# A key tile ahead of the query code, and scan products from PSUM, in a two-layer vision tower

## The chip, the cores and the metric

One core of a Trainium2 chip runs the whole program in one launch. The metric is the device time of an execution in microseconds; less is better. The engines are named as the profile has them: PE is TensorE (PEld its weight loads), DVE is VectorE, ACT is ScalarE, POOL is GpSimd, SP is SyncE, which here only issues DMAs. TensorE writes PSUM, eight banks of 512 float32 numbers in each of 128 partitions; VectorE and ScalarE read PSUM and SBUF.

## The reference, cut to what matters

Sixteen images become 37 tokens each (592 in all, 256 wide). Two layers follow, each with a mixer and a mixture of experts. The change touches two places. The first is the preparation of layer 0's attention: a shared code for keys and values, a code for queries, content parts of both, and rotary parts (16 heads, 32 wide each):

```python
kv_c = x @ W_kv
kv_c = kv_c * jax.lax.rsqrt(jnp.mean(kv_c * kv_c, axis=-1, keepdims=True) + EPS) * g_kv
q_c = x @ W_q
k_content = heads(kv_c @ W_kdec, HEAD_DIM)
v = heads(kv_c @ W_vdec, HEAD_DIM)
q_content = heads(q_c @ W_qdec, HEAD_DIM)
k_rope = _apply_rope(heads(x @ W_krope, ROPE_DIM), cos, sin)
q_rope = _apply_rope(heads(q_c @ W_qrope, ROPE_DIM), cos, sin)
scores = jnp.einsum('bhqd,bhkd->bhqk', q, k) * scale      # then mask, softmax, times v, times W_o
```

The second is the mixer of layer 1, a state-space recurrence over the tokens of an image with 16 states n for each of 256 channels:

```python
dA = dtt[:, :, None] * A
barA = jnp.exp(dA)
inp_term = jnp.einsum('bdn,bn,bd->bn', dA, bt, ut)
h = barA * h + inp_term[:, None, :]
y = jnp.einsum('bdn,bn->bd', h, ct) + Dp * ut
```

## The kernel before, in words

It is written by hand: each engine has its own queue of instructions in program order, and semaphores (`wait_ge`, `then_inc`) tie the queues together. An instruction that waits holds all that is queued behind it on its engine. Channels or features lie on the 128 partitions, the 592 tokens along the free dimension, split in two halves of 296 where a matmul's output must fit a bank. A float32 matmul appears as two records in the trace.

*Attention's preparation.* TensorE makes the five token tiles of the key-value code (`kvq_mm` 1 to 5), then the query code from `wq` (four matmuls, eight records), then the transposes of the normalised key-value code. VectorE copies the query code to SBUF (`qc`), ScalarE the transposed key-value code (`kvn`). TensorE then makes twelve tiles in a fixed order through four pairs of banks: eight rotary tiles (`ROPE_TILE`; query and key by turns; a query tile is two matmuls from `wqa`, a key tile four from `wkar` and the normalised tokens `xT`) and four content tiles (query and key, `CONTENT_TILE`). For each rotary tile VectorE makes two products with the tables (line 1079) and turns one by a shuffle (line 1091); GpSimd adds the two (line 589), VectorE itself those of the last. ScalarE copies the content tiles to `qk` (lines 749, 752). Then TensorE writes the masks for the first group of three images (line 1749), and adds the scores of four head quads m (line 1757); three V products (`make_v`, line 1785) stand between them, the last scores behind all three. ScalarE copies the first V (`keep_v`, line 760) and makes the exponentials (line 781), each with a bias from VectorE's maximum (line 1105).

*The scan.* For each state n and each half c of the channels VectorE runs one `tensor_tensor_scan` over all tokens (line 1384): decays `barA`, made by ScalarE four ahead (line 882), times the running state, plus the input row, which TensorE has broadcast over the partitions into a PSUM pair (lines 2053, 2054; even n in banks 0 and 1, odd n in 2 and 3). States go to `hs`, a ring of three n. Each is multiplied with a row `cb` that DMAs broadcast from DRAM: the upper half's products are GpSimd's (line 670), the lower half's GpSimd's for n in `BY_POOL` (line 665) and VectorE's otherwise (line 1390: n = 3, 7, 11, 14, 15). TensorE adds each product to banks 4 to 7 by a matmul with the identity (line 2034), three to four n behind the scans. Its order for n from 4 on:

```python
add_low(n - 4)
add_up(n - 4)
pe.wait_ge(scanned, 2 * n - 2)
broadcast(2 * (n % 2), inp3, n, ib_mm)
```

Behind broadcast 15 it adds what is left, and then transposes the sums into token rows (line 2047), on which VectorE takes the statistics of the next layer norm.

Of the kernel before, what the change touches and what calls it, by code (L numbers as in the profile page):

```python
# [20 lines left out]
T = 37  # L21
# [71 lines left out]
def vit_tower(nc, A, out):  # L93
    ctx = ExitStack()
    with ctx:
# [215 lines left out]
        rope_turned = sem("rope_turned")  # L311
        v_mm, v_ready, pool_zeroed = sem("v_mm"), sem("v_ready"), sem("pool_zeroed")
# [59 lines left out]
        BY_POOL = (0, 1, 2, 4, 5, 6, 8, 9, 10, 12, 13)  # L372
# [58 lines left out]
        def _(sp):  # L431
# [14 lines left out]
            for dst, name in ((wqa, "wqa"), (wqb, "wqb"), (w0flat[:, 2304:2304 + 2 * T + 2], "ropeq"), (wkar, "wkar")):  # L446
                sp.dma_start(dst, A[name]).then_inc(attn2_in, 16)
# [13 lines left out]
            sp.wait_ge(rope_mm, 12)  # L461
# [121 lines left out]
        def _(pool):  # L583
# [3 lines left out]
            for k in range(7):  # L587
                pool.wait_ge(rope_turned, 2 * k + 2)
                nc.gpsimd.tensor_tensor(qk[:, k % 2, k // 2, 0, :], rt[:, k % 4, 0, :], rt[:, k % 4, 1, :],  # L589
                                        ALU.add).then_inc(rope_done, 1)  # L590
# [68 lines left out]
            for n in range(NS - 1):  # L659
# [7 lines left out]
                pool.wait_ge(scanned, 2 * n + 2)  # L667
# [37 lines left out]
        def _(act):  # L705
# [22 lines left out]
            for t in range(NTILE):  # L728
                act.wait_ge(kvq_mm, t + 1)
                nc.scalar.activation(kvsq[:, t, :], PS[:, KV_BANK[t], 0:R_KV], ACT.Square,  # L730
                                     accum_out=ssq[:, t:t + 1]).then_inc(sq_rms_ready, 1)
# [3 lines left out]
            for t in range(NTILE):  # L735
                nc.scalar.activation(kvrow[:, t, :], PS[:, KV_BANK[t], 0:R_KV], ACT.Copy,
                                     scale=rrms[:, t:t + 1]).then_inc(kvrow_kvn_ready, 1)
# [3 lines left out]
            act.wait_ge(attn2_in, 4 * 16)  # L741
            for p in range(2):
                for side in range(2):
                    tile = CONTENT_TILE[p] + side
                    act.wait_ge(rope_mm, tile + 1)
                    src = PS[:, 2 * (tile % 4):2 * (tile % 4) + 2, 0:HALF]
# [128 lines left out]
            for n in range(NS):  # L875
                for c in range(2):
                    k = 2 * n + c
# [97 lines left out]
        def _(dve):  # L975
# [99 lines left out]
            dve.wait_ge(attn2_in, 4 * 16)  # L1075

            def rope_product(k, j):
                bank = 2 * (ROPE_TILE[k] % 4)
# [3 lines left out]
                    (ropet if k % 2 else ropeq)[:, j, :].unsqueeze(1).unsqueeze(1).broadcast_to([P, 2, 8, T]), ALU.mult)  # L1082

            for k in range(8):
                dve.wait_ge(rope_mm, ROPE_TILE[k] + 1)
# [288 lines left out]
            IB = [PS[:, 2 * q:2 + 2 * q, :].rearrange("p b n -> p (b n)")[:, 0:NT] for q in range(2)]  # L1374
            for n in range(1, NS):
                dve.wait_ge(ib_mm, n + 2)
                for c in range(2):
                    k = 2 * n + c
                    dve.wait_ge(barA_ready, k + 1)
                    if n >= STATES and c:  # L1380
                        dve.wait_ge(hcp_ready, n - STATES + 1)
                    elif n >= STATES:
                        low_product(dve, n - STATES)
                    nc.vector.tensor_tensor_scan(hs[:, n % STATES, c, :], barA[:, k % BA, :], IB[n % 2], 0.0, ALU.mult, ALU.add).then_inc(scanned, 1)  # L1384
                    if n not in BY_POOL and c == (n < NS - 1):
                        rows_landed(dve, n)
                        dve.wait_ge(scanned, 2 * n + 1)
                        if n >= 3:
                            dve.wait_ge(hc_used, n - 2)
                        nc.vector.tensor_tensor(hc[:, n % 3, :], hs[:, n % STATES, 0, :], cb[:, n % CROWS, :],  # L1390
                                                ALU.mult).then_inc(hc_ready, 1)
            dve.wait_ge(scanned, 2 * NS)
            dve.wait_ge(upper_used, NS - 3)
            for x in (slice(c0, c0 + width) for c0, width in YT_PARTS):
                nc.vector.tensor_tensor(hc[:, 3 + (NS - 1) % 3, x], hs[:, (NS - 1) % STATES, 1, x], cb[:, (NS - 1) % CROWS, x],
# [257 lines left out]
        def _(pe):  # L1653
# [44 lines left out]
            for t in range(NTILE):  # L1698
                if t == 2:
                    transpose_xn(0, (NTILE - 1,))  # L1700
                if t in (0, NTILE - 1):
                    need_xT(0, t // (NTILE - 1))
                for c in range(2):
                    last = mm(PS[:, KV_BANK[t], 0:R_KV], xT[:, c, t * P:(t + 1) * P], wkv[:, c, :], start=c == 0, stop=c == 1)
                last.then_inc(kvq_mm, 1)
            for n in range(2):
                for c in range(2):
                    last = mm(PS[:, 2 + n, 0:HALF], wq[:, c, :], xT[:, c, half(n)], start=c == 0, stop=c == 1)
            last.then_inc(kvq_mm, 1)
            for t in range(NTILE):  # L1710
                pe.wait_ge(kvrow_kvn_ready, t + 1)
                last = nc.tensor.transpose(PS[0:R_KV, 4 + t // 4, (t % 4) * P:(t % 4 + 1) * P], kvrow[:, t, :], ident[:, :])
            last.then_inc(kvq_mm, 1)
            pe.wait_ge(rrms_qc_ready, 2)
            pe.wait_ge(attn2_in, 4 * 16)
            pe.wait_ge(dve_zeroed, 3)
# [694 lines left out]
```

## Time and profile before

| | us |
|---|---|
| median of three runs | 404.78 |
| their lowest and highest | 403.87, 405.51 |
| the profiled execution | 403.67 |
| its span in the trace | 402.0 |
| TensorE busy | 379.5 (94%) |
| VectorE busy | 249.6 (62%) |
| GpSimd busy | 148.8 (37%) |
| ScalarE busy | 145.6 (36%) |

The mean granted TensorE clock is 0.996 of full speed. Busy shares are means over some twenty stages; which engine sets the pace differs from stage to stage. In a row of the timeline the numbers are the start (us from the span's start) and the length in us, then engine, line, operation, output and inputs, shapes, and after x the number of instructions that the row merges; in brackets stands the idle time before it and what ended it.

### The profile page before, as it was taken

How to read it: one execution, taken by the hardware profiler on the slowest of the kernel's cores; microseconds unless marked ns; L12 is line 12 of the kernel's file. 1: busy time of each engine (PE TensorE's matmuls, PEld its weight loads, DVE VectorE, ACT ScalarE, POOL GpSimd, SP SyncE). 2: the span in 40 equal slices, each digit the busy share in tenths (PEclk: the TensorE clock that was granted, in tenths of full speed). 3: DMA queues.
4: the chain of work that ended last, by engine and by line, in shares of the span. 5: the costliest groups of instructions: out<-in, count | busy, mean ns of one | idle time of the engine just before them, and what ended most of it. 6: DMA issues, size and time to landing. Idle time of an engine off the chain costs nothing. (4 is left out here: it accounts for less than half of the span.)

```text
span 402.0 us, 8240 instructions
## 1 busy us (share of the span) xinstructions
PE 379.5 (94%) x2711; PEld 297.2 (74%) x2711; DVE 249.6 (62%) x637; ACT 145.6 (36%) x367; POOL 148.8 (37%) x123
## 2 busy tenths in 40 slices
PE   8989979879999999999999999969999999999994
PEld 5767647667789999999886476546666787788863
DVE  1749777856961122221356999997879765666546
ACT  1051377884421111122207965551600133323310
POOL 3005435440047200100570189971000276755550
PEclk9999999999999999999999999999999999999998
DMA  7655492001059878784342143320104777977564
GB/s 242 219 151 183 108 377 95 2 3 62 2 159 391 312 272 292 265 278 144 97 129 91 50 156 118 110 78 2 61 4 121 241 209 200 260 201 188 99 155 132
DMA packets 32464, 62.88 MB, mean 156 GB/s; under 512 B 6606, under 2 KB 20285, under 8 KB 30125
## 3 DMA queue, kind: packets, MB, share of 16 engines
q1 hardware_dynamic: 26861, 51.14, 38.6%
q0 software_dynamic: 5280, 11.03, 11.8%
q8 instruction: 19, 0.31, 0.3%
q10 hardware_dynamic: 288, 0.26, 0.2%
q14 instruction: 16, 0.13, 0.1%
HBM read 49.80 MB, written 12.63 MB: 155 GB/s over the span
## 5 line engine op out<-in xcount | busy, mean ns | idle before, releaser
L2124 PE MATMUL PS<-xT,w1s 128*128 128x384 f32 (+2 forms) x192 | 53.0, 417 | 0.0
L2124 PEld LDWEIGHTS PS<-xT,w1s 128*128 128x128 f32 x192 | 33.1, 190 | 12.1 <-issue 0.4
L679 POOL DMA_INDIRECT scratch<-xg,idx_nxt x18 | 17.9, 995 | 60.2 <-DVE idx_nxt L1556 39.6
L1384 DVE TENSOR_TENSOR_SCAN scratch<-scratch,PS 128x592 f32<-128x592 f32 x30 | 38.9, 1360 | 0.0
L2034 PE MATMUL PS<-scratch,ident 128*128 128x384 f32 (+1 forms) x136 | 37.8, 422 | 0.7 <-POOL scratch L670 0.7
L1971 PE MATMUL PS<-scratch,w0dn 128*128 128x144 f32 (+1 forms) x256 | 37.0, 298 | 0.0
L1960 PE MATMUL PS<-scratch,w0up 128*128 128x144 f32 (+1 forms) x256 | 36.7, 296 | 0.0
L849 ACT ACTIVATE scratch<-PS 128x288 f32<-128x288 f32 (+1 forms) x32 | 13.8, 431 | 60.6 <-PE PS L1960 60.6
L1960 PEld LDWEIGHTS PS<-scratch,w0up 128*128 128x128 f32 x256 | 34.7, 190 | 0.2 <-DVE scratch L1266 0.2
L1971 PEld LDWEIGHTS PS<-scratch,w0dn 128*128 128x128 f32 x256 | 34.7, 190 | 0.2
L2034 PEld LDWEIGHTS PS<-scratch,ident 128*128 128x128 f32 x136 | 24.1, 190 | 11.9 <-POOL scratch L670 1.0
L1289 DVE COPY scratch<-PS 128x144 f32<-128x144 f32 (+1 forms) x16 | 5.1, 320 | 41.6 <-PE PS L1971 41.6
L882 ACT ACTIVATE scratch<-scratch,a_neg 128x576 f32<-128x576 f32 x32 | 24.5, 774 | 17.4 <-DVE scratch L1384 17.4
L698 POOL DMA_INDIRECT acc<-scratch,idx_cur x16 | 27.4, 1710 | 9.1 <-POOLq L674 6.7
L2143 PE MATMUL PS<-w1s,scratch 128*128 128x256 f32 (+1 forms) x116 | 29.5, 384 | 0.9 <-DVE scratch L1419 0.7
L919 ACT ACTIVATE scratch<-PS 128x384 f32<-128x384 f32 (+2 forms) x24 | 10.1, 419 | 50.4 <-PE PS L2124 50.4
L596 POOL TENSOR_TENSOR scratch<-scratch,rsum 111x888 f32<-111x888 f32 (+1 forms) x12 | 18.1, 1505 | 24.1 <-DVE rsum L1123 24.1
L1437 DVE SCALAR_TENSOR_TENSOR h<-PS,gates,h 128x256 f32<-128x256 f32 (+1 forms) x48 | 21.3, 479 | 7.2 <-PE PS L2143 6.8
L625 POOL DMA_DIRECT2D scratch<-by_expert x8 | 5.2, 653 | 50.6 <-PE PS L1920 45.6
L2143 PEld LDWEIGHTS PS<-w1s,scratch 128*128 128x128 f32 (+1 forms) x116 | 20.1, 186 | 4.8 <-issue 1.1
L670 POOL TENSOR_TENSOR scratch<-scratch 128x592 f32<-128x592 f32 x15 | 22.5, 1512 | 0.7 <-issue 0.7
L589 POOL TENSOR_TENSOR scratch<-scratch 128x592 f32<-128x592 f32 x7 | 10.1, 1445 | 32.9 <-DVE scratch L1091 32.9
(346 smaller groups left out, 745.3 us busy)
## 6 DMA issues: line engine op xcount, KB each, us to landing
w0dn<-in_w0dn SPq DMA_DIRECT2D x9, 1024.0 KB, 6.3
w0up<-in_w0up SPq DMA_DIRECT2D x9, 1024.0 KB, 6.5
w0dn<-in_w SPq DMA_DIRECT2D x16, 384.0 KB, 3.8
scratch<-rows_c SPq DMA_DIRECT2D x14, 296.0 KB, 3.3
w1s<-in_w SPq DMA_DIRECT2D x14, 256.0 KB, 3.2
by_expert<-zeros SPq DMA_DIRECT2D x1, 1920.0 KB, 11.5
w1s<-in_w SPq DMA_DIRECT2D x14, 128.0 KB, 3.8
w0up<-in_patchesT SPq DMA_DIRECT2D x6, 296.0 KB, 4.5
```

The lines of the kernel that those rows point to most:

```text
L596: nc.gpsimd.tensor_tensor(prob[0:rows, u % PROBS, :, 0:rows], prob[0:rows, u % PROBS, :, 0:rows], rsum[0:rows, g % 2, 8 * x:8 * x + 8].uns ...
L670: nc.gpsimd.tensor_tensor(hc[:, 3 + n % 3, :], hs[:, n % STATES, 1, :], cb[:, n % CROWS, :], ALU.mult).then_inc(hcp_ready, 1)
L679: nc.gpsimd.indirect_dma_start(xe1[:, half, q, :], None, xg, bass.IndirectOffsetOnAxis(ap=idx_nxt[:, q:q + 1], axis=0)).then_inc(xe1_in[q] ...
L698: nc.gpsimd.indirect_dma_start(acc[q], bass.IndirectOffsetOnAxis(ap=idx_cur[:, s, q:q + 1], axis=0), ysp[:, q, :], None, compute_op=ALU.ad ...
L882: nc.scalar.activation(barA[:, k % BA, :].rearrange("p (b t) -> p b t", b=B)[:, :, 1:T], dt[:, c, :].rearrange("p (b t) -> p b t", b=B)[:, ...
L1384: nc.vector.tensor_tensor_scan(hs[:, n % STATES, c, :], barA[:, k % BA, :], IB[n % 2], 0.0, ALU.mult, ALU.add).then_inc(scanned, 1)
L1437: done = nc.vector.scalar_tensor_tensor(h[0:ROWS[t], t, :], y, gate(t), h[0:ROWS[t], t, :], ALU.mult, ALU.add)
L1960: last = mm(PS[:, z, (f % 2) * width:(f % 2 + 1) * width], w0up[:, s, c, f * P:(f + 1) * P], xeT[:, s, c, 0:width], start=c == 0, stop=c == 1)
L1971: last = mm(PS[:, 4 + c, 0:width], w0dn[:, s, f, c * P:(c + 1) * P], hTi[:, f, s * TS:s * TS + width], start=f == 0, stop=f == FT0 - 1)
L2034: last = mm(PS[:, 4 + 2 * c + p, 0:width], ident[:, :], src[:, c0:c0 + width], start=start, stop=True, skip_group_check=True)
L2124: last = mm(PS[:, (2 * n if bank is None else bank) + j, 0:width], w1s[:, s, w:w + F1], xT[:, c, c0:c0 + width], start=c == 0, stop=c == 1)
L2143: done = mm(PS[0:ROWS[t], out_bank(x, grp, last), (t % 2) * D:(t % 2 + 1) * D], hT1[:, s, t * P:t * P + ROWS[t]], w1s[:, s, 4 * F1:4 * F1 ...
```

## The change

- SP issues `wkar` first of the rope loads, on a semaphore of its own (`pos_in`, which is free by then), and the three others in the order wqa, ropeq, wqb.
- The eight rotary tiles have a new order, `ROPE_OF`: key 0, query 0, query 1, key 1, key 2, query 2, query 3, key 3, with banks of their own. Key tile 0 comes ahead of the query code; the query code is written to banks 4 and 5, and ScalarE copies it in two halves in place of VectorE's one copy. The key-value transposes move to banks 0 and 1. The last content tile is now the last tile of all.
- The third quad's scores come ahead of the first V, and the last quad's ahead of the second and third V.
- In the scan, VectorE's own lower products are for n = 4, 9, 13, 15 (twelve n by GpSimd in place of eleven). For 4, 9 and 13 the upper half is scanned first; the lower half's states are then written over the input row in PSUM, and the product, which reads them there, is issued behind the first scan of the next n. TensorE's broadcast of n + 2 waits for that product. For n = 15 both halves are written to PSUM.

```diff
-        BY_POOL = (0, 1, 2, 4, 5, 6, 8, 9, 10, 12, 13)
+        BY_POOL = tuple(n for n in range(NS) if n not in (4, 9, 13, 15))
+        IB = [PS[:, 2 * q:2 + 2 * q, :].rearrange("p b n -> p (b n)")[:, 0:NT] for q in range(2)]
+        HALF_OF = [(0, 1) if n in BY_POOL or n == NS - 1 else (1, 0) for n in range(NS)]
...
             sp.wait_ge(embed_mm, NTILE)
-            for dst, name in ((wqa, "wqa"), (wqb, "wqb"), (w0flat[:, 2304:2304 + 2 * T + 2], "ropeq"), (wkar, "wkar")):
+            sp.dma_start(wkar, A["wkar"]).then_inc(wkar_in, 16)
+            for dst, name in ((wqa, "wqa"), (w0flat[:, 2304:2304 + 2 * T + 2], "ropeq"), (wqb, "wqb")):
                 sp.dma_start(dst, A[name]).then_inc(attn2_in, 16)
...
-            sp.wait_ge(rope_mm, 12)
+            sp.wait_ge(rope_mm, 8)
+            sp.wait_ge(content_mm, EMBEDDED + 4)
...
-        ROPE_TILE, CONTENT_TILE = (0, 1, 4, 5, 6, 7, 10, 11), (2, 8)
+        Q, K = 0, 1
+        ROPE_OF = ((K, 0), (Q, 0), (Q, 1), (K, 1), (K, 2), (Q, 2), (Q, 3), (K, 3))
+        ROPE_BANK, CONTENT_BANK = (2, 6, 4, 2, 6, 4, 6, 4), (0, 2, 0, 2)
-        KV_BANK = (0, 6, 7, 5, 1)
+        KV_AT = ((0, 0), (6, 0), (7, 0), (1, 0), (0, R_KV))
-        V_BANK = (4, 5, 7)
+        V_BANK = (7, 4, 5)
...
(GpSimd)
-                pool.wait_ge(scanned, 2 * n + 2)
+                pool.wait_ge(scanned, 2 * n + 1 + HALF_OF[n].index(1))
...
(ScalarE)
-            act.wait_ge(kvq_mm, NTILE + 2)
-            nc.scalar.activation(kvn[0:R_KV, :], PS[0:R_KV, 4:6, :].rearrange("p b n -> p (b n)")[:, 0:NT], ACT.Copy,
+            for n in range(2):
+                act.wait_ge(kvq_mm, NTILE + 1 + n)
+                nc.scalar.copy(qc[:, half(n)], PS[:, 4 + n, 0:HALF]).then_inc(rrms_qc_ready, 1)
+            act.wait_ge(kvq_mm, NTILE + 3)
+            nc.scalar.activation(kvn[0:R_KV, :], PS[0:R_KV, 0:2, :].rearrange("p b n -> p (b n)")[:, 0:NT], ACT.Copy,
...
(VectorE)
-            dve.wait_ge(kvq_mm, NTILE + 1)
-            nc.vector.tensor_copy(qc.rearrange("p (b n) -> p b n", b=2), PS[:, 2:4, 0:HALF]).then_inc(rrms_qc_ready, 1)
...
+            def own_product(n, scans):
+                rows_landed(dve, n)
+                dve.wait_ge(scanned, scans)
+                dve.wait_ge(hc_used, n - 2)
+                nc.vector.tensor_tensor(hc[:, n % 3, :], IB[n % 2 if n < NS - 1 else 0], cb[:, n % CROWS, :],
+                                        ALU.mult).then_inc(hc_ready, 1)
...
-                    nc.vector.tensor_tensor_scan(hs[:, n % STATES, c, :], barA[:, k % BA, :], IB[n % 2], 0.0, ALU.mult, ALU.add).then_inc(scanned, 1)
-                    if n not in BY_POOL and c == (n < NS - 1):
-                        rows_landed(dve, n)
-                        dve.wait_ge(scanned, 2 * n + 1)
...
-                        nc.vector.tensor_tensor(hc[:, n % 3, :], hs[:, n % STATES, 0, :], cb[:, n % CROWS, :],
-                                                ALU.mult).then_inc(hc_ready, 1)
+                    if n == NS - 1:
+                        to = IB[c]
+                        dve.wait_ge(scanned, k)
+                    elif n in BY_POOL or c:
+                        to = hs[:, n % STATES, c, :]
...
+                    else:
+                        to = IB[n % 2]
+                    nc.vector.tensor_tensor_scan(to, barA[:, k % BA, :], IB[n % 2], 0.0, ALU.mult, ALU.add).then_inc(scanned, 1)
+                    if at == 0 and n - 1 > 0 and n - 1 not in BY_POOL:
+                        own_product(n - 1, 2 * n)
+                    if at == 0 and n == NS - 1:
+                        own_product(n, 2 * n + 1)
...
(TensorE: rotary and content tiles)
+            pe.wait_ge(wkar_in, WKAR_IN)
+            rope_tile(0)
+            for n in range(2):
+                for c in range(2):
+                    last = mm(PS[:, 4 + n, 0:HALF], wq[:, c, :], xT[:, c, half(n)], start=c == 0, stop=c == 1)
+                last.then_inc(kvq_mm, 1)
+            pe.wait_ge(kvrow_kvn_ready, NTILE)
+            for t in range(NTILE):
+                last = nc.tensor.transpose(PS[0:R_KV, t // 4, (t % 4) * P:(t % 4 + 1) * P], kvrow[:, t, :], ident[:, :])
+            last.then_inc(kvq_mm, 1)
+            pe.wait_ge(attn2_in, 3 * 16)
+            pe.wait_ge(rrms_qc_ready, 1 + 2)
+            rope_tile(1)
+            rope_tile(2)
+            pe.wait_ge(rope_read, 1)
+            rope_tile(3)
+            pe.wait_ge(kvrow_kvn_ready, NTILE + 1)
+            content_tile(0)
+            pe.wait_ge(rope_read, 2)
+            rope_tile(4)
+            pe.wait_ge(rope_read, 3)
+            rope_tile(5)
+            pe.wait_ge(rope_read, 4)
+            pe.wait_ge(dve_zeroed, 3)
+            content_tile(1)
+            pe.wait_ge(kvrow_kvn_ready, CONTENT_READ + 1)
+            content_tile(2)
+            pe.wait_ge(rope_read, 5)
+            rope_tile(6)
+            pe.wait_ge(rope_read, 6)
+            rope_tile(7)
+            pe.wait_ge(kvrow_kvn_ready, CONTENT_READ + 2)
+            content_tile(3)
...
(TensorE: scores and V)
+            pe.wait_ge(rope_done, 6)
+            scores_of(0, 2)
             pe.wait_ge(rope_read, 7)
             make_v(0)
-            pe.wait_ge(rope_done, 6)
-            scores_of(0, 2)
+            pe.wait_ge(rope_done, 7)
+            pe.wait_ge(rope_turned, 17)
+            scores_of(0, 3).then_inc(s_mm, 1)
             make_v(1)
             pe.wait_ge(rope_read, 8)
             make_v(2)
-            pe.wait_ge(rope_done, 7)
-            pe.wait_ge(rope_turned, 17)
-            scores_of(0, 3).then_inc(s_mm, 1)
...
(TensorE: scan)
                 pe.wait_ge(scanned, 2 * n - 2)
-                broadcast(2 * (n % 2), inp3, n, ib_mm)
+                if n - 2 not in BY_POOL:
+                    low_product(pe, n - 2)
+                broadcast(inp3, n)
```

## Rows read from the trace of the kernel before

**Rows 1.** Timeline of VectorE in the scan: scans and lower products.

```profile
238.18 1.10 DVE L1390 TENSOR_TENSOR scratch<-scratch 128x592 f32<-128x592 f32 x1
...
239.21 10.32 DVE L1384 TENSOR_TENSOR_SCAN scratch<-scratch,PS 128x592 f32<-128x592 f32 x8
...
249.45 1.56 DVE L1390 TENSOR_TENSOR scratch<-scratch 128x592 f32<-128x592 f32 x1
...
261.18 3.00 DVE L1390 TENSOR_TENSOR scratch<-scratch 128x592 f32<-128x592 f32 x1
...
264.09 7.76 DVE L1384 TENSOR_TENSOR_SCAN scratch<-scratch,PS 128x592 f32<-128x592 f32 x6
...
271.78 0.74 DVE L1390 TENSOR_TENSOR scratch<-scratch 128x592 f32<-128x592 f32 x1
```

**Rows 2.** Timeline of GpSimd: a rotary addition, and products in the scan.

```profile
32.20 1.44 POOL L589 TENSOR_TENSOR scratch<-scratch 128x592 f32<-128x592 f32 x1 [28.43 <-DVE scratch L1091]
...
232.99 1.45 POOL L665 TENSOR_TENSOR scratch<-scratch 128x592 f32<-128x592 f32 x1 [1.11 <-issue]
...
260.66 2.88 POOL L670 TENSOR_TENSOR scratch<-scratch 128x592 f32<-128x592 f32 x2
```

**Rows 3.** Timeline of VectorE: rotary products k = 1, 2 and 7.

```profile
32.01 1.44 DVE L1079 TENSOR_TENSOR scratch<-PS,ropet 128x592 f32<-128x592 f32 x2
...
34.80 1.46 DVE L1079 TENSOR_TENSOR scratch<-PS,w0up 128x592 f32<-128x592 f32 x2 [0.60 <-PE PS L1719]
...
45.18 1.44 DVE L1079 TENSOR_TENSOR scratch<-PS,ropet 128x592 f32<-128x592 f32 x2
```

**Rows 4.** Timeline of TensorE in the scan: broadcasts 4 and 15, the additions.

```profile
238.55 0.38 PE L2053 MATMUL PS<-inp,sel 96*128 96x512 bf16 x1
...
238.77 0.20 PE L2054 MATMUL PS<-inp,sel 96*128 96x80 bf16 x1
...
269.36 0.39 PE L2053 MATMUL PS<-inp,sel 96*128 96x512 bf16 x1
...
269.62 8.38 PE L2034 MATMUL PS<-scratch,ident 128*128 128x384 f32 x32
```

**Rows 5.** Timeline of TensorE: masks, first V, later V, last scores.

```profile
44.62 0.92 PE L1749 MATMUL PS<-maskb,identb 111*111 111x444 bf16 x4
...
46.44 1.12 PE L1785 MATMUL PS<-wvdec,scratch 128*111 128x256 f32 x4
...
48.08 2.10 PE L1785 MATMUL PS<-wvdec,scratch 128*111 128x256 f32 x8
...
50.11 0.66 PE L1757 MATMUL PS<-scratch 32*111 32x111 f32 x16
```

**Rows 6.** Timeline of ScalarE: first V copy, table load, first exponential.

```profile
47.65 0.65 ACT L760 COPY scratch<-PS 111x256 f32<-111x256 f32 x2 [4.92 <-PE PS L1785]
...
48.32 1.28 ACT L781 ACT_TABLE_LOAD   x1
...
51.48 0.35 ACT L781 ACTIVATE scratch<-PS,mx 111x111 f32<-111x111 f32 x1 [1.89 <-DVE mx L1105]
```

**Rows 7.** Timeline: first rope load's issue, query code, first query and key tiles.

```profile
18.30 0.33 SPq L447 DMA_DIRECT2D w0up<-in_wqa  x1
...
25.44 2.21 PE L1708 MATMUL PS<-xT,wq 128*128 128x296 f32 x8
...
28.52 1.26 PE L1719 MATMUL PS<-scratch,w0up 128*128 128x296 f32 x4 [0.32 <-DVE scratch L1073]
...
29.62 2.16 PE L1723 MATMUL PS<-xT,w0up 128*128 128x296 f32 x8
```

**Rows 8.** DMA issues from 15 to 60 us: size, us to landing.

```profile
w0up<-in_wkar SPq DMA_DIRECT2D x1, 512.0 KB, 4.5
```

**Rows 9.** Timeline of ScalarE: a table load and the function behind it.

```profile
214.75 1.28 ACT L862 ACT_TABLE_LOAD   x1
...
216.04 0.23 ACT L862 ACTIVATE a_neg<-a_log 128x32 f32<-128x32 f32 x1
```

More of the change, by code:

```diff
@@ L875, in _ @@
             for n in range(NS):
-                for c in range(2):
-                    k = 2 * n + c
+                for at, c in enumerate(HALF_OF[n]):
+                    k = 2 * n + at
                     if k >= BA:
@@ L1702, in _ @@
                     need_xT(0, t // (NTILE - 1))
+                if t == NTILE - 1:
+                    pe.wait_ge(sq_rms_ready, 1)
                 for c in range(2):
-                    last = mm(PS[:, KV_BANK[t], 0:R_KV], xT[:, c, t * P:(t + 1) * P], wkv[:, c, :], start=c == 0, stop=c == 1)
+                    last = mm(kv_of(t), xT[:, c, t * P:(t + 1) * P], wkv[:, c, :], start=c == 0, stop=c == 1)
                 last.then_inc(kvq_mm, 1)
[L1706 to L1716, printed above, removed]
             def q_rope(bank, n, m):
@@ L1730, in k_content, with rope_tile @@
                 return mm(PS[:, bank + n, 0:HALF], wkac[:, p, :], kvn[:, half(n)], start=True, stop=True)
-            made = {ROPE_TILE[k]: ((q_rope, k_rope)[k % 2], k // 2) for k in range(8)}
-            made |= {CONTENT_TILE[p] + side: ((q_content, k_content)[side], p) for p in range(2) for side in range(2)}
-            for tile in range(12):
-                if tile == CONTENT_TILE[0]:
-                    pe.wait_ge(kvrow_kvn_ready, NTILE + 1)
-                if tile - 4 in ROPE_TILE:
-                    pe.wait_ge(rope_read, ROPE_TILE.index(tile - 4) + 1)
-                elif tile >= 4:
-                    pe.wait_ge(kvrow_kvn_ready, CONTENT_READ + tile - 5)
-                product, at = made[tile]
+            def rope_tile(k):
+                side, m = ROPE_OF[k]
@@ L1742, in _, with content_tile @@
                 for n in range(2):
-                    last = product(2 * (tile % 4), n, at)
+                    last = (q_rope, k_rope)[side](ROPE_BANK[k], n, m)
                 last.then_inc(rope_mm, 1)
+            def content_tile(i):
+                for n in range(2):
+                    last = (q_content, k_content)[i % 2](CONTENT_BANK[i], n, i // 2)
+                last.then_inc(content_mm, 1)
+            pe.wait_ge(wkar_in, WKAR_IN)
+            rope_tile(0)
+            for n in range(2):
+                for c in range(2):
+                    last = mm(PS[:, 4 + n, 0:HALF], wq[:, c, :], xT[:, c, half(n)], start=c == 0, stop=c == 1)
+                last.then_inc(kvq_mm, 1)
@@ L2049, in y_rows, with broadcast @@
                 return last
-            def broadcast(bank, row, n, done, row_of=sel):
-                mm(PS[:, bank, 0:512], row_of[:, n, :], row[:, 0:512], start=True, stop=True)
-                mm(PS[:, bank + 1, 0:NT - 512], row_of[:, n, :], row[:, 512:NT], start=True, stop=True).then_inc(done, 1)
+            def broadcast(row, n, row_of=sel):
+                mm(IB[n % 2][:, 0:512], row_of[:, n, :], row[:, 0:512], start=True, stop=True)
+                mm(IB[n % 2][:, 512:NT], row_of[:, n, :], row[:, 512:NT], start=True, stop=True).then_inc(ib_mm, 1)
             def add_low(n):
@@ L2069, in _ @@
             pe.wait_ge(du_ready, 3)
-            broadcast(2, inpT, 1, ib_mm, sel_f)
+            broadcast(inpT, 1, sel_f)
             keep_busy(7, 2)
@@ L2074, in _ @@
             pe.wait_ge(scanned, 2)
-            broadcast(0, inpT, 2, ib_mm, sel_f)
+            broadcast(inpT, 2, sel_f)
             add_to_yT(du[:, 1, :], 1, start=True)
@@ L2079, in _ @@
             pe.wait_ge(inp_part, 3)
-            broadcast(2, inp3, 3, ib_mm)
+            broadcast(inp3, 3)
             add_h(1)
```

45 lines of the change are left out of this document (24 added, 21 removed).

## The prediction

> **What bounds the kernel now.** I read the page first: TensorE is busy 94% of the span, but that is an average over stages with different limits, so I went on to the two stretches that the diff edits. The chain of waits reaches back only to 260 us, so for the earlier stretch I used the timeline and the list of waits.
>
> In the scan, VectorE sets the pace at first: eight scans start 1.28 us apart without a gap (from 239.21 to the product at 249.45) [rows 1]. What is to be seen between them is the products of two SBUF tiles that VectorE makes for n = 3, 7, 11: 1.10, 1.56 and 3.00 us, where the same product for n = 14 took 0.74 [rows 1]. The long one began at 261.18 and ended at 264.18; GpSimd's two products ran from 260.66 to 263.54 [rows 1, 2]. So VectorE stood until GpSimd was through with both, and needed some 0.64 us after that. At 32.01 VectorE made products of a PSUM bank and an SBUF table while GpSimd was adding from 32.20: 1.44 us for two, and GpSimd kept its 1.44 [rows 2, 3]. A product that reads PSUM is not held.
>
> From the last broadcast on, TensorE sets the end: broadcast 15 starts at 269.36 and the sixteen halves of additions behind it (32 records) run without a hole to 278.00 [rows 4]. The transposes and the normalisation follow these. So what counts in the scan is when broadcast 15 starts, not when VectorE ends.
>
> In the attention's preparation VectorE takes one rotary tile each 2.08 us (five steps from 34.80 to 45.18) [rows 3]. Then the order of TensorE's queue counts: the last scores start at 50.11, behind the two last V products, which took from 48.08 on 2.03 us [rows 5]. ScalarE had kept the first V at 47.65 and loaded its table at 48.32, and idled 1.89 us until the first exponential at 51.48, which VectorE's maximum released [rows 6]. From there on ScalarE and VectorE hand each other the work group by group, so a shift of that exponential goes through to the end.
>
> **The scan, part by part.** Removed: VectorE's SBUF products for n = 3, 7, 11, 14. Added: products from PSUM for n = 4, 9, 13 (and 15 as before). I price such a product at 0.72 (half of the 1.44 for two) [rows 3] against the removed 1.10, 1.56 and 3.00.
>
> The removed 1.10 is not all gain. Scan 4 needs broadcast 4, whose two matmuls end at 238.97 (238.77 and 0.20) [rows 4]; nothing ahead of that on TensorE changes. With 0.1 for the signal, scan 4 can start at 239.07, against 239.21: 0.14 gained there. From 239.07 on VectorE runs twenty scans of n = 4 to 13 and the first of n = 14, 21 x 1.28 = 26.88, and three products, 3 x 0.72 = 2.16: product 13 ends at 268.11.
>
> Broadcast 15 overwrites the bank that product 13 reads, and the change has TensorE wait for that product. This is the price of keeping a state in PSUM. Before, the broadcast waited for the fourth of six scans from 264.09 (start 267.93, and 7.76 - 5 x 1.28 = 1.36 long: 269.29) and began 0.07 later [rows 1, 4]. After: 268.11 + 0.07 = 268.18. The gain is 269.36 - 268.18 = 1.18 us. Queued behind that wait on TensorE are the tail's additions; before it, it idles some 1.8 us, as it does nothing between the additions of n = 11 and broadcast 15. Broadcasts 6 and 11 get the same wait, but VectorE runs a 1.28 us scan behind each of these products, and a broadcast takes 0.42 (238.55 to 238.97), so 0.7 us of cover is left.
>
> The tail itself stays as it is: the same additions, 8.6 us from broadcast 15 to the end. VectorE's last products end near 273.7, GpSimd's last at 271.9 (27 products of 1.44 from 232.99, one more than before) [rows 2], and TensorE reaches them after 274. GpSimd must also free states in time: scan 4 starts with the upper half, which needs GpSimd's fourth product, done at 232.99 + 4 x 1.44 = 238.75, 0.3 before 239.07; the first scan of n = 9 needs its thirteenth, 251.7 against 252.6; after that the margins are over 1 us. The new rows for the products and the exponentials for the scans are made several microseconds ahead, as before.
>
> Not in the trace: a scan that writes PSUM, in place. Three lie ahead of product 13. The nearest rows are the scans that read PSUM and write SBUF (1.28) and the products, which take 0.72 from PSUM and 0.74 from SBUF; by these a PSUM operand costs nothing, and I take 0. At the other end, an extra step of the engine per element, which is what a product takes, would add some 0.7 us to each: 2.1 in all, more than the gain. A gain from writing PSUM has no row for it, as the scan is set by its recurrence of over two product steps per element.
>
> What a PSUM source costs has a rule. The rows give 0.72 against 0.74, so no more than SBUF [rows 1, 3]. The Trainium skill, page "VectorE: DVE Perf Modes", section on the TRN2 errata, has a fixed term of 120 cycles for a PSUM source against 58 for an SBUF source. By it, as an estimate, three products would cost 0.19 us more, and the scan would gain 1.0 instead of 1.18; the rows here don't bear it out.
>
> **The attention's preparation, part by part.** wkar moves from the fourth place in SP's queue to the first, 18.30; its landing takes 4.5, so it is there by 22.8, ahead of 25.44 where TensorE wants it [rows 7, 8]. The other three rope loads move back by one issue, and are wanted only at 30. TensorE now makes the first key tile at 25.44 (2.0 to the next start; 2.16 with its tail), then the query code, 27.44 to 29.62. ScalarE copies it by halves; the second half, between 0.35 (a 111-column exponential) and 0.65 (all of the V copy), I put at 0.45 [rows 6]: 30.15. VectorE loses its own copy of the code; it would have waited there anyway. The five transposes fit before it. The first query tile goes at 30.2 instead of 28.52, lasts 1.26 [rows 7], and VectorE takes it (k = 1) at 31.6; before, k = 1 began at 32.01. The rest goes at 2.08: TensorE's tiles are ready 0.2 us or more ahead of each, the hole before 34.80 (2.79 after 32.01, not 2.08) closes, and k = 7 starts at 44.1, not 45.18 [rows 3].
>
> But scores start later. The last key tile needs the bank of k = 5: 31.6 + 4 x 2.08 + 1.44 = 41.35, so it runs 41.45 to 43.45; the last content tile, now behind it, ends near 44.65; ScalarE's copy (0.65) and signals give 45.5 for the masks, against 44.62. From there, by the old steps: 1.82 for masks and the first two scores, 1.64 for third scores and first V (48.08 - 44.62 in all) [rows 5], so the first V ends at 49.05, before at 47.56; the last scores follow and end at 49.6, before at 50.77. Their maximum would release ScalarE 0.71 later, as before (50.77 to 51.48), at 50.33. That would be 1.15 us gained.
>
> It is not all had: ScalarE's queue is first V copy 0.65, table load 1.28, exponentials [rows 6]. With the first V at 49.05 this ends at 51.05. The load that lay under the wait for scores is now on the path. The gain is 51.48 - 51.05 = 0.43. The two later V products start at 49.5 and are done at 51.6, long before ScalarE copies them at 53.7. SP's wait for the last tiles ends at 44.65 instead of 44.8, so the shared weights come no later.
>
> **Sum.** 1.18 + 0.43 = 1.61 us. The profiled execution took 403.67 (span 402.0, and 1.67 around it): it becomes 402.06. It lies 1.11 below the median of the three runs, 404.78, so for the median I forecast 403.2. The three runs spread from 403.87 to 405.51; under 0.5%, 2.0 us, a difference of this kernel can hardly be told from none.
>
> **Rivals.** *The load stays hidden, or the scan gets nearer to VectorE's full relief.* Should the exponentials follow the maximum, 1.15 instead of 0.43, and the scan start at once, 1.5: 2.65 us, 402.1. For it: VectorE sheds 5.7 us of products for 2.2. Against: the order on ScalarE. 24%.
>
> *The scan gains nothing,* because broadcast 15 stands behind product 13. If scans into PSUM cost 0.4 each, the 1.18 is gone: 404.4. For it: no row has such a scan. 18%.
>
> *Slower: scans in place take twice as long,* as one bank is read and written: 3 x 1.28 = 3.84, less 1.61: +2.2 us, 407.0. It decides from 0.54 us a scan on. Against: PSUM reads beside writes elsewhere show no cost. 6%.
>
> *A table load takes more than its record.* Rows: an exponential starts 0.01 us after the load of 214.75 ended (216.03 to 216.04) [rows 9]. If instead another load's length passed behind the load, 51.05 would be 52.33, and the first stretch 0.85 worse than before: total gain 0.33, 404.45. The Trainium skill, page "ScalarE: Activation LUTs", section "What ACT_TABLE_LOAD costs", counts such a drain of about 1.38 us behind the load; row 216.04 speaks against it. 2%.
>
> My forecast has the other 50%, 402.4 to 404.0 by itself (products and half copies priced 0.1 off, and the spread of runs).
>
> **Range and chances.** 401.4 to 404.7 leaves out the slower rival and the ends of the others. Faster by over 0.5% (below 402.8): most of the first rival and a quarter of the forecast, 0.34. Slower by over 0.5%: 0.07. Within: 0.59.
>
> **What would show it.** Right: no VectorE product over 0.8 us in the scan; GpSimd at 1.44 throughout; broadcast 15 about 1.2 us nearer to broadcast 4 (from 30.8 to 29.6 us); the table load directly ahead of the first exponential, with no idle time behind it; the last scores ahead of V. Wrong: scans into PSUM longer than 1.36; TensorE waiting for products at broadcasts 6 or 11; a later first exponential than 51.48.

## The result, and the profile after

The changed kernel takes 402.79 us (median of 21 runs, 400.91 to 404.24), the kernel before 404.41 (21 runs on the same chips, 402.28 to 408.69): a ratio of 0.9947, interval 0.9929 to 0.9964, or 2.1 us. The difference of the two medians is 1.62 us, 0.40%. The sum was 1.61. So whether the bound of 0.5% was passed depends on the measure: the ratio lies a hair past it, the medians don't reach it, and the interval holds it. The profiled execution took 402.67 (span 401.0) against 403.67.

The timeline of the changed kernel in the attention's preparation (lines are those of the changed kernel):

```profile
23.22 1.10 PE L1731 MATMUL PS<-wkv,xT 128*128 128x64 f32 x8
...
25.67 2.21 PE L1739 MATMUL PS<-xT,w0up 128*128 128x296 f32 x8
27.72 2.16 PE L1763 MATMUL PS<-xT,wq 128*128 128x296 f32 x8
...
29.91 0.41 ACT L752 COPY scratch<-PS 128x296 f32<-128x296 f32 x1 [0.59 <-PE PS L1763]
...
31.74 1.46 DVE L1091 TENSOR_TENSOR scratch<-PS,w0up 128x592 f32<-128x592 f32 x2 [1.54 <-PE PS L1735]
...
44.20 1.43 DVE L1091 TENSOR_TENSOR scratch<-PS,ropet 128x592 f32<-128x592 f32 x2
...
45.54 0.96 PE L1796 MATMUL PS<-maskb,identb 111*111 111x444 bf16 x4 [0.74 <-ACT scratch L767]
...
47.79 1.12 PE L1832 MATMUL PS<-wvdec,scratch 128*111 128x256 f32 x4
...
48.84 0.66 PE L1804 MATMUL PS<-scratch 32*111 32x111 f32 x16
49.00 0.65 ACT L775 COPY scratch<-PS 111x256 f32<-111x256 f32 x2 [3.52 <-PE PS L1832]
...
49.56 1.15 DVE L1119 TENSOR_REDUCE mx<-PS 111x4 f32<-111x444 f32 x2 [2.38 <-PE PS L1804]
49.66 1.28 ACT L796 ACT_TABLE_LOAD   x1
...
50.96 0.35 ACT L796 ACTIVATE scratch<-PS,mx 111x111 f32<-111x111 f32 x1
```

The chain that was forecast is there: key tile, query code, ScalarE's half copies, VectorE's k = 1 [rows 3, 7], the masks later than before [rows 5], and at the end V copy, table load and first exponential back to back on ScalarE, with no idle time where there was 1.89 [rows 6]. This execution began 0.23 late (its first key-value matmul starts at 23.22, before at 22.99), so I compare distances from that matmul: the first exponential comes 27.74 behind it, before 28.49.

The timeline of the changed kernel in the scan, from broadcast 4 to the statistics of the next layer norm:

```profile
239.21 0.38 PE L2100 MATMUL PS<-inp,sel 96*128 96x512 bf16 x1
...
240.97 1.37 DVE L1412 TENSOR_TENSOR_SCAN PS<-scratch,PS 128x592 f32<-128x592 f32 x1
...
243.53 0.75 DVE L1393 TENSOR_TENSOR scratch<-PS,scratch 128x592 f32<-128x592 f32 x1
...
257.88 0.38 PE L2100 MATMUL PS<-inp,sel 96*128 96x512 bf16 x1 [1.69 <-DVE scratch L1393]
...
265.97 2.83 POOL L682 TENSOR_TENSOR scratch<-scratch 128x592 f32<-128x592 f32 x2
...
267.89 0.75 DVE L1393 TENSOR_TENSOR scratch<-PS,scratch 128x592 f32<-128x592 f32 x1
...
268.78 0.38 PE L2100 MATMUL PS<-inp,sel 96*128 96x512 bf16 x1 [1.45 <-DVE scratch L1393]
...
269.03 8.21 PE L2081 MATMUL PS<-scratch,ident 128*128 128x384 f32 x32
...
279.64 0.38 DVE L1010 BATCH_NORM_AGGREGATE mv<-stats 128x2 f32<-128x6 f32 x4
```

A scan into PSUM takes 1.37 us, a product from PSUM 0.75, beside GpSimd products that keep their 1.42 (half of 2.83). The brackets of the two later broadcasts show the new wait for VectorE's product. Broadcast 15 stands 29.57 behind broadcast 4, before 30.81 [rows 4]; the norm's aggregation 40.43 behind it, before 41.84 (280.39).

Between the two stretches lies what no one forecast. TensorE's work in the windows from 97 us (columns: window, us, busy with the number of records, granted clock, DMA share, GB/s):

```profile
97.00:98.00 1.00, 1.00 (x11) 1.00 0.08 16
98.00:99.00 1.00, 1.00 (x8) 0.89 0.00 0
99.00:100.00 1.00, 1.00 (x3) 0.50 0.00 0
100.00:101.00 1.00, 1.00 (x4) 0.50 0.00 0
101.00:102.00 1.00, 1.00 (x4) 0.50 0.03 8
102.00:103.00 1.00, 1.00 (x5) 0.91 0.00 0
```

The granted clock fell to 0.50, the 1.2 GHz level of the two, just as the first expert matmuls began, behind twenty router records of 8 columns. The first sixteen expert records (eight float32 matmuls) took 5.92 us, in the kernel before 4.23:

```profile
98.56 5.92 PE L1949 MATMUL PS<-xT,w0up 128*128 128x296 f32 x16
```

```profile
22.99 1.10 PE L1704 MATMUL PS<-wkv,xT 128*128 128x64 f32 x8
...
99.13 4.23 PE L1902 MATMUL PS<-xT,w0up 128*128 128x296 f32 x16
...
280.39 0.38 DVE L995 BATCH_NORM_AGGREGATE mv<-stats 128x2 f32<-128x6 f32 x4
```

The sixteen records are 1.69 longer, and the stretch that they lie in, from the first exponential to broadcast 4, came out 1.18 longer, more than the attention's part had gained. The span of this execution is shorter by only 1.0: +0.23 (start), -0.75 (to the first exponential), +1.18 (from there to broadcast 4, the fall among it), -1.41 (to the aggregation) and -0.25 (behind it).

### The profile page after: what moved, and what is told of

It is laid out like the page before. It is cut to its first block and busy times, and to the rows that moved or that the text cites. A ratio compares the mean times of both kernels' runs of the same rounds, so it can differ in the third digit from the quotient of the medians.

```text
span 401.0 us, 8244 instructions
## 1 busy us (share of the span) xinstructions
PE 379.7 (95%) x2711; PEld 298.7 (74%) x2711; DVE 245.2 (61%) x635; ACT 146.5 (37%) x369; POOL 148.6 (37%) x124
## 5 line engine op out<-in xcount | busy, mean ns | idle before, releaser
L1412 DVE TENSOR_TENSOR_SCAN scratch<-scratch,PS 128x592 f32<-128x592 f32 x25 | 32.7, 1364 | 0.7 <-PE PS L2101 0.7
L601 POOL TENSOR_TENSOR scratch<-scratch 128x592 f32<-128x592 f32 x7 | 10.1, 1442 | 32.0 <-DVE scratch L1105 32.0
L682 POOL TENSOR_TENSOR scratch<-scratch 128x592 f32<-128x592 f32 x15 | 21.4, 1435 | 0.0
```

Of the source, the lines that this page charges most:

```text
L682: nc.gpsimd.tensor_tensor(hc[:, 3 + n % 3, :], hs[:, n % STATES, 1, :], cb[:, n % CROWS, :], ALU.mult).then_inc(hcp_ready, 1)
L1412: nc.vector.tensor_tensor_scan(to, barA[:, k % BA, :], IB[n % 2], 0.0, ALU.mult, ALU.add).then_inc(scanned, 1)
```

## The experiments

All ten were timed in five rounds beside the kernel before. "First exponential" is counted from the first key-value matmul, "aggregation" from broadcast 4, in the profiled execution; the last column is the time of the first sixteen expert records. Medians of different rows can come from different rounds, in which the kernel before took 404.42 to 405.07, so the ratios are what compares.

| kernel | median us | ratio to before (interval) | first exp. | aggregation | 16 records |
|---|---|---|---|---|---|
| before | | 1 | 28.49 | 41.84 | 4.23 |
| changed, again | 402.61 | 0.9932 (0.9905 to 0.9958) | 27.74 | 40.66 | 5.90 |
| scan part alone | 403.51 | 0.9957 (0.9931 to 0.9983) | 28.50 | 40.48 | 4.23 |
| attention part alone | 403.41 | 0.9967 (0.9943 to 0.9991) | 27.73 | 40.90 | 5.92 |
| products back from SBUF | 405.17 | 1.0004 (0.9979 to 1.0029) | 27.74 | 43.06 | 5.92 |
| tail's hole filled | 401.45 | 0.9913 (0.9888 to 0.9939) | 27.74 | 39.70 | 5.92 |
| table loaded early | 401.58 | 0.9918 (0.9886 to 0.9950) | 27.00 | 40.49 | 5.92 |
| V ahead, as before | 404.05 | 0.9997 (0.9962 to 1.0032) | 29.22 | 40.47 | 4.23 |
| filler ahead of the router | 402.54 | 0.9951 (0.9921 to 0.9981) | 27.74 | 40.43 | 4.23 |
| hole filled, table early | 400.52 | 0.9897 (0.9863 to 0.9931) | 26.99 | 39.43 | 5.93 |
| these and the filler | 401.15 | 0.9892 (0.9845 to 0.9940) | 26.99 | 39.51 | 4.23 |

**The two parts apart.** The first run is the changed kernel as it is. The second takes only the scan's edits:

```diff
+        BY_POOL = tuple(n for n in range(NS) if n not in (4, 9, 13, 15))
...
+                    if at == 0 and n - 1 > 0 and n - 1 not in BY_POOL:
+                        own_product(n - 1, 2 * n)
```

the third only those of the attention's preparation:

```diff
+        ROPE_OF = ((K, 0), (Q, 0), (Q, 1), (K, 1), (K, 2), (Q, 2), (Q, 3), (K, 3))
...
+            for n in range(2):
+                act.wait_ge(kvq_mm, NTILE + 1 + n)
+                nc.scalar.copy(qc[:, half(n)], PS[:, 4 + n, 0:HALF]).then_inc(rrms_qc_ready, 1)
```

> The changed kernel once more, for a second profile of it. In the first profile TensorE's granted clock stood at 0.50 from 98.9 to 102.1 us, in layer 0's router and first expert matmuls, and the sixteen records there took 5.92 us against 4.23 before. If that fall belongs to the single execution, this profile lacks it, or has it elsewhere, and the start of the expert stage lies about 0.8 us (the attention's gain) ahead of the kernel before instead of behind it. If the change itself brings the fall (by what runs when), it is here again at the same place. Time: 0.995 of before either way.

> The kernel before with the scan's part of the change alone. My sum: broadcast 15 starts 29.6 us behind broadcast 4 instead of 30.8, so 1.2 us less, ratio 0.997. If instead VectorE's whole relief counted, about 3.4 us less (its scan products end 3.4 us earlier), ratio 0.9915. If PSUM scans cost, no product of VectorE would show it but scans above 1.40 us would.

> The kernel before with the attention's part alone. My sum: the first exponential 0.4 to 0.8 us earlier than before, measured from the first key-value matmul (28.5 us behind it before, 27.7 to 28.1 after), ratio 0.998 to 0.999. If the last scores set it, 1.2 us earlier, ratio 0.997. Together with the scan's part the two ratios should multiply to the whole change's, 0.995; if they multiply to much nearer 1, something else in the combination gains.

Each part alone makes the kernel faster, by 0.43% and 0.33%, and each mark moves with its own part: the first exponential to 27.73 with the attention's alone, and not with the scan's (28.50). The fall of the clock is there again in the second profile of the changed kernel (5.90) and with the attention's part alone (5.92), not with the scan's (4.23). The aggregation is another matter: with the scan's code as before it came at 40.90, not at 41.84. The timeline of that run shows why (broadcasts 4 and 15, VectorE's and GpSimd's products):

```profile
238.48 1.55 DVE L1402 TENSOR_TENSOR scratch<-scratch 128x592 f32<-128x592 f32 x1
...
238.85 0.38 PE L2087 MATMUL PS<-inp,sel 96*128 96x512 bf16 x1
...
250.19 1.58 DVE L1402 TENSOR_TENSOR scratch<-scratch 128x592 f32<-128x592 f32 x1
...
261.42 3.41 POOL L680 TENSOR_TENSOR scratch<-scratch 128x592 f32<-128x592 f32 x2
261.93 1.59 DVE L1402 TENSOR_TENSOR scratch<-scratch 128x592 f32<-128x592 f32 x1
...
268.71 0.39 PE L2087 MATMUL PS<-inp,sel 96*128 96x512 bf16 x1
```

The same three products took 1.10, 1.56 and 3.00 in the profiled execution of before [rows 1]. Here VectorE was held behind one GpSimd product each time, and the second GpSimd product then waited for VectorE: two took 3.41 instead of 2.88 [rows 2]. The three together took 4.72 here and 5.66 in before, and the difference of 0.94 is all of the 0.95 by which broadcast 15 stands nearer to broadcast 4 here (29.86 against 30.81). The third product began 0.52 behind its GpSimd product in before and 0.51 here, yet was held behind two and behind one: so the 3.00 from which my scan's gain was worked out is one outcome of several, not a fixed price. The six profiled executions of the new scan as it stands all lie at 40.43 to 40.66, so the change gains 0.24 to 1.4 there, by which of the two profiles of the old scan it is set against. Which outcome is the usual one no profile shows. The timed runs of the scan part alone lean to the larger gain without deciding it: 0.43% is 1.7 us (0.7 to 2.8), of which some 0.5 may be the clock's (its mean was 0.9947 in these runs and 0.9926 in those of before; an estimate by the straight line in the last section).

**The products back from SBUF.** VectorE's products stay on n = 4, 9, 13, but the states go to SBUF again, and TensorE's broadcasts no longer wait for the products:

```diff
-                nc.vector.tensor_tensor(hc[:, n % 3, :], IB[n % 2 if n < NS - 1 else 0], cb[:, n % CROWS, :],
+                nc.vector.tensor_tensor(hc[:, n % 3, :], hs[:, n % STATES, 0, :] if n < NS - 1 else IB[0], cb[:, n % CROWS, :],
...
-                    elif n in BY_POOL or c:
+                    else:
                         to = hs[:, n % STATES, c, :]
...
-                    else:
-                        to = IB[n % 2]
...
-                if n - 2 not in BY_POOL:
-                    low_product(pe, n - 2)
```

> The changed kernel, but the states of n = 4, 9 and 13 are written to SBUF, so VectorE's products read two SBUF tiles as before, at the new places; broadcast 15 then needs no wait for product 13. If the hold by GpSimd is what the products cost, at least two of the three last over 1.0 us (0.75 from PSUM) and GpSimd has records over 1.9 us beside them; the scan then loses 0.4 to 2 us of VectorE time per product, but wins the wait back: broadcast 15 from 0.5 us later to 1.2 us earlier than in the changed kernel. If PSUM is not the point and the new places are, all three last 0.75 and the time is lower than the changed kernel's by some 1 us.

Its timeline about the product of n = 9:

```profile
257.28 2.86 POOL L682 TENSOR_TENSOR scratch<-scratch 128x592 f32<-128x592 f32 x2
...
257.56 4.60 DVE L1393 TENSOR_TENSOR scratch<-scratch 128x592 f32<-128x592 f32 x1
...
260.07 1.46 POOL L677 TENSOR_TENSOR scratch<-scratch 128x592 f32<-128x592 f32 x1
```

The product began 0.28 behind GpSimd's first, and ended 0.63 after GpSimd's third (261.53): 4.60 us instead of 0.75. The other two took 0.80 and 0.74, so one product was held where I had expected at least two; beside the 0.80 it was GpSimd that waited (two products in 3.37). Broadcast 15 came 2.6 later than in the changed kernel, outside the range expected for it. The whole gain of the change is gone, at 1.0004, though not all of it by this: the clock fell once more, from 263.0 to 266.4, in a stretch in which TensorE had stood idle for 3.45 us, and these runs' median clock was 0.9905 against 0.994. The hold between two SBUF sources and GpSimd is what the move to PSUM removes. The Trainium skill, page "SBUF — State Buffer", section "Who interferes with whom", has this rule: a VectorE instruction with two SBUF inputs and a GpSimd instruction that reads SBUF exclude each other, and one with at most one SBUF input, outside the two-port modes, does not contend with GpSimd. The rows agree, 0.75 against 4.60.

**The hole ahead of broadcast 15.** TensorE idles 1.45 us there, by its bracket. One reduction that is ready by then, the lower one of n = 12, is moved into it:

```diff
                 add_up(n - 4)
+                if n == NS - 1:
+                    add_low(NS - 4)
...
-                add_low(n)
+                if n > NS - 4:
+                    add_low(n)
```

> The changed kernel with the additions of the lower half of n = 12 moved ahead of broadcast 15, into the 1.45 us that TensorE idles there for product 13. If the tail behind broadcast 15 sets the end of the scan, as I hold, the records behind it drop from 32 to 28 and the statistics of layer 1's second norm come 1.0 us earlier, measured from broadcast 4 (40.4 us behind it in the changed kernel, 39.4 here); time 0.9975 of the changed kernel. If VectorE's last products set it, nothing moves.

The aggregation came 0.73 earlier, and in the run with the next edit as well (below) the full 1.00; in the first, broadcast 15 itself stood at 29.84 behind broadcast 4, 0.27 later than in the changed kernel. VectorE's first scan of n = 4 was released there by GpSimd's fourth product, after 1.01 us of idle time. In the second profile of the changed kernel it did too, and the aggregation came 0.23 later (40.66): the 0.3 of margin that the prediction saw at this place is not always there. So TensorE does set the end from there on: what it need not do behind the broadcast comes back one for one.

**The table load.** A dummy exponential of five columns, ahead of the first V copy, draws the load forward; the other run puts the first V and the scores back in the old order.

```diff
+            nc.scalar.activation(rms[:, :], rrms[:, :], ACT.Exp, scale=1e-3)
```

```diff
-            pe.wait_ge(rope_done, 6)
-            scores_of(0, 2)
             pe.wait_ge(rope_read, 7)
             make_v(0)
+            pe.wait_ge(rope_done, 6)
+            scores_of(0, 2)
+            pe.wait_ge(rope_read, 8)
+            make_v(1)
+            make_v(2)
             pe.wait_ge(rope_done, 7)
             pe.wait_ge(rope_turned, 17)
             scores_of(0, 3).then_inc(s_mm, 1)
-            make_v(1)
-            pe.wait_ge(rope_read, 8)
-            make_v(2)
```

> The changed kernel with one small exponential on ScalarE (five columns, its result unused) ahead of the first V copy, so the table is loaded at some 45.5 us, while ScalarE has nothing to do. If the load behind the V copy is what holds the first exponential, as I hold, it comes 0.75 us earlier (27.0 us behind the first key-value matmul instead of 27.74) and then waits for the maximum. If the scores or the V hold it, nothing moves. It also shifts all that follows by 0.75: if TensorE's clock still falls at the first expert matmuls the fall belongs to the work there; if it is gone or elsewhere, the fall depends on when the work comes.

> The changed kernel with the old order of scores and V: first V, third scores, the two other V, last scores. By my sum the last scores end 2.1 us later (51.6 instead of 49.5) and the first exponential follows by 0.7, 1.4 us later than in the changed kernel (29.1 us behind the first key-value matmul instead of 27.74), and later than before. If the order is worth nothing since ScalarE's queue sets the exponential anyway, it stays within 0.2 of 27.74.

ScalarE's timeline with the early load, and VectorE's maximum:

```profile
45.53 1.28 ACT L769 ACT_TABLE_LOAD   x1
...
49.03 0.65 ACT L776 COPY scratch<-PS 111x256 f32<-111x256 f32 x2 [2.00 <-PE PS L1833]
49.59 1.15 DVE L1120 TENSOR_REDUCE mx<-PS 111x4 f32<-111x444 f32 x2 [2.38 <-PE PS L1805]
50.25 0.35 ACT L797 ACTIVATE scratch<-PS,mx 111x111 f32<-111x111 f32 x1 [0.57 <-DVE mx L1120]
```

ScalarE's timeline with V first:

```profile
49.22 1.28 ACT L796 ACT_TABLE_LOAD   x1
...
52.39 0.35 ACT L796 ACTIVATE scratch<-PS,mx 111x111 f32<-111x111 f32 x1 [1.89 <-DVE mx L1119]
```

With the load out of the way the maximum releases the exponential, 0.57 behind the V copy, and it starts 27.00 behind the first matmul: 0.74 gained, and no more, since the maximum is next in line. With V first the load is hidden again under 1.89 of idle time, as before [rows 6], but the exponential is at 29.22, later than before: the new order of tiles and scores pays only together. The swap is worth 1.48; the new tile order by itself costs 0.73 at this mark.

**The clock's fall.** Four more filler matmuls (of 512 columns, on a tile of zeros) are put ahead of the router of layer 0, where two stood; the last argument counts them:

```diff
-            transpose_xn(1, (NTILE - 1,), 2)
+            transpose_xn(1, (NTILE - 1,), 6)
```

> The changed kernel with four more filler matmuls of 512 columns ahead of layer 0's router matmuls (six instead of two). They cost up to 0.85 us on TensorE's path. If the fall of the granted clock to 0.50 at the first expert matmuls comes of the light work just ahead of it (router matmuls of 8 columns, small transposes), the fall is gone and the sixteen records take 4.2 us instead of 5.9: 0.8 us less in sum. If the fall comes of something else, it stays and the kernel loses 0.85 us.

TensorE's timeline (fillers, router, first expert records):

```profile
95.47 1.46 PE L1684 MATMUL PS<-zerosb 128*128 128x512 bf16 x6
...
96.77 2.29 PE L1931 MATMUL PS<-rw,xT 128*128 128x8 f32 x20
...
98.92 4.23 PE L1949 MATMUL PS<-xT,w0up 128*128 128x296 f32 x16
```

The fall is gone, and the sixteen records are back at 4.23. Counted from the first key-value matmul, the expert-down matmuls start 0.61 earlier (94.08 against 94.69). The measured time doesn't show it: ratios of 0.9951 against 0.9947 and 0.9932 for the changed kernel, with intervals of 0.2 to 0.3% to either side. What goes with a fall shows in the stretch from the first exponential to broadcast 4: it lasts 187.06 and 187.07 us in the two profiles with two fillers and no fall ahead of broadcast 4 (V ahead and before), 188.24 to 188.30 in the eight with one, and 187.59 and 187.81 with six fillers. So a fall goes with 1.2 us there, and the fillers win back some half of it, too little for these intervals.

**Both gains together, and the filler with them.** The two edits of the hole and the table load in one kernel, and the same with the filler.

> The changed kernel with both single edits at once: the reduction of state 12 ahead of the last broadcast, and a dummy exponential ahead of the V copies, so that the table load lies there. If the two gains are independent, the first exponential starts 27.0 us behind the first key-value matmul and the third norm's aggregation 39.7 us behind broadcast 4, and the kernel runs some 1.5 us under the changed kernel: ratio to the kernel before 0.988 to 0.991. If the attention's gain is given back where the TensorE clock falls at the first expert matmuls (5.9 us for 16 instead of 4.2), the ratio still moves, because that fall is already in the changed kernel. If the gains do not add, the ratio stays at 0.992.

> The same with four further filler transposes ahead of the first layer's router, as in the run with that edit alone. If the clock's fall at the first expert matmuls is a cost of its own that the filler removes, the 16 matmuls take 4.2 us instead of 5.9, the router comes 0.7 us later, and the kernel runs another 0.6 to 1.0 us under the version without the filler. If the fall comes and goes between executions, or falls elsewhere instead, the two versions run the same within 0.3%.

TensorE's end of the scan in the first of them:

```profile
264.21 3.23 PE L2082 MATMUL PS<-scratch,ident 128*128 128x384 f32 x12
...
267.89 0.38 PE L2101 MATMUL PS<-inp,sel 96*128 96x512 bf16 x1 [0.46 <-DVE scratch L1394]
268.15 7.21 PE L2082 MATMUL PS<-scratch,ident 128*128 128x384 f32 x28
...
277.75 0.38 DVE L1011 BATCH_NORM_AGGREGATE mv<-stats 128x2 f32<-128x6 f32 x4
```

Broadcast 15 now waits 0.46 instead of 1.45, and 28 records of additions are left behind it instead of 32, 7.21 us instead of 8.21. The gains add: 26.99 and 39.43. At 400.52 us, 0.9897 of before, it is the fastest of these by its median, 4.2 us under the kernel before. With the filler the ratio is the same within the interval.

## Why the prediction came out as it did

The time lies in the range, 0.4 us under the forecast. Faster by over 0.5% had 0.34 and no difference 0.59; the ratio's interval reaches to both sides of that bound. That the medians differ by 1.62, beside a sum of 1.61, is luck in part: in the profiled execution the scan and the attention gained more than forecast (1.41 and 0.75), and the stretch between them, which the sum leaves unchanged, lost 1.18. What missed is the size of the attention's term and this loss, which was not in the sum at all; and the scan's term rests on a base that one execution showed and another did not.

- *Broadcast 15* was forecast 1.18 nearer to broadcast 4, and stood 1.24 nearer in the profiled execution. Product 13, broadcast, additions follow in the forecast order. A scan into PSUM takes 1.37, the product 0.75; both rivals that rested on a dear scan are out. By the letter 1.37 is past the sign of being wrong, 1.36, but scans into SBUF took 1.36 to 1.39 in the same profile, and both kinds start 1.28 apart. (The prediction calls a scan over two product steps long; its own rows make it 1.8, from 1.28 and 0.72.)
- *The base of that 1.18* is not fixed. I took the 3.00 us of one product for what the kernel does. The attention part alone, with the old scan, shows 1.59 for it, and broadcast 15 at 29.86; against that the new scan gains 0.24 to 0.47 at the aggregation, by the executions above. How often each occurs wasn't measured. The timed runs of the scan part alone lean to the larger gain. The spread of the runs decides nothing: 2.7 us with the old scan (attention part alone), 5.9 with the new (V ahead).
- *TensorE waits at broadcasts 6 and 11*, which I had named as a sign of being wrong: 0.40 (at 244.42) and 1.69. It costs nothing, as forecast in the working: VectorE runs the next scan meanwhile and shows no idle time, and the additions only close up. The sign was badly chosen; it should have been an idle VectorE.
- *The tail* gained 0.17 more, as the 32 records of additions took 8.21 instead of 8.38 [rows 4]. They did not run without a hole before: a weight load at 274.74 came after 0.22 us of idle time, released by VectorE's product of n = 14, and in the changed kernel no such wait is left.
- *The attention's term* was 0.43 and measured 0.75 at the first exponential. No step is far off: counted from the first key-value matmul, k = 1 came 0.09 earlier than forecast (its half copy took 0.41, not 0.45), k = 7 0.13, the masks 0.19, the first V's copy 0.28, the exponential 0.32. Small allowances, all in the same direction.
- *The table load* is on the path behind the V copy, as forecast; drawing it forward gave 0.74, where the sum has 0.72 (51.05 less 50.33).
- *No drain beside the load:* the first V copy ends at 49.65, the load runs from 49.66 to 50.94, and the exponential starts at 50.96. The Trainium skill, page "ScalarE: Activation LUTs", section "What ACT_TABLE_LOAD costs", adds about 1.38 us of drain to the load at each switch of tables; this load shows none on either side, and the measurement decides.
- *The clock at the first expert matmuls* was in no step. In the profiles it fell there in all seven executions in which the first exponential came at 27.74 or earlier and the router had two fillers, and in none of the three at 28.49 or later. TensorE's order there is unchanged, and in the changed kernel's profile 0.57 us earlier; why that is enough is open. In the scan part alone the clock fell elsewhere instead (54.5 to 57.9).

The two parts by themselves, 0.43% and 0.33%, make 0.76% or 3.1 us, the whole 0.53% and 0.68% in its two measurements; the intervals are too wide to say that anything is lost between them. Part of the measured gain may be the clock's: in the second measurement the mean granted clock was 0.9942 in the runs of the changed kernel and 0.9926 in those of the kernel before, which is about 0.4 us by the straight line in the last section, an estimate.

The rival "full relief" put 2.65 us on having both the load and the wait for product 13 out of the way. That kernel wasn't this one, but could be made of it: the two edits that move the load away and fill the wait gave 0.75 and 1.00 on their marks.

## What to carry to other kernels

A product that reads two SBUF tiles beside a busy GpSimd has no fixed price: look at the same line in several executions before a gain is worked out from one long row, and read one source from PSUM if a bank can be held. When a wait is moved off an engine's path, look at what stood hidden in the idle time that it left (here a table load), and move that too. Look at the granted clock of the stages behind the one that became faster: here one of them took back more (1.18) than the attention's part had won (0.75).

## What the runs showed of the hardware

- A VectorE product of two SBUF tiles can be held behind three GpSimd products in a row (4.60 us), and GpSimd behind it (two products in 3.41 instead of 2.88); with one source in PSUM neither is.
- A scan that overwrites its own input row in PSUM takes 1.37 us; one that writes SBUF took 1.37 as well (at 269.24 in the run with the hole filled).
- The granted clock can fall to its lower level in mid-run, at places that differ between these kernels: at 98.7 us in the changed one, at 54.5 with the scan part alone, at 263.0 as well with the products in SBUF. At the expert matmuls sixteen records took 1.69 us longer by it. Over 82 timed runs of the kernel before, 0.01 less mean clock goes with 2.5 us more (a straight line through them).
